# Four banks of score columns and six buffers of P: columns and values in pairs of steps, V's turned blocks spread, the division behind V's tiles

## The chip, the cores and the metric

The kernel runs on one core of one Trainium2 chip. The metric is device time in microseconds (us) of one execution. Times of single instructions come from one profiled execution of the kernel before.

## The reference

A transformer block on an input of 8 images of 32x32 tokens with 384 channels, in float32: layer norm; windowed attention (14x14 windows after padding to 42x42, 12 heads of 32 channels, relative positions added per row and per column); projection and residual; layer norm; a two-layer MLP of 1536 hidden channels with the exact GELU, and residual.

```python
attn = jnp.einsum('bqc,bkc->bqk', q * scale, k)
attn = (attn.reshape(-1, WS, WS, WS, WS) + rel_h[:, :, :, :, None] + rel_w[:, :, :, None, :]).reshape(-1, N, N)
attn = jax.nn.softmax(attn, axis=-1)
out = jnp.einsum('bqk,bkc->bqc', attn, v)
```

## The kernel before, in words

Two stages follow one another. Stage 1 does the layer norm and the attention, stage 2 the projection and the MLP; the change is in stage 1 alone.

Stage 1 runs over 24 groups: 8 images (i) times 3 groups of four heads (g). A group has two halves, n = 2g and n = 2g + 1, each of two heads (e). The halves use two slots (z = n % 2) of the operands Xs (queries, rows of relative positions, maxima) and Ks (keys). In each half TensorE computes the scores once, row by row, so that VectorE can take each query's maximum (`scores`, L291 to L315, into the two banks of ps), and a second time turned, keys in partitions (`columns`, L328 to L359, into the two banks of pt) with the maxima subtracted by a row of the operands. ScalarE takes the exponentials from pt into P (`exps`, L548), and TensorE multiplies P by V into po (`values`, L361 to L388). These matmuls write 33 rows for head 0 at partition 0 and 33 for head 1 at partition 64, so the weights are 33 columns wide ("narrow" below); all other matmuls of the stage use weights of 98 to 128 columns ("wide"; the maxima's turn, with 20, apart). A half has 12 units u (four windows, padding keys and own keys, each for two heads), taken in six steps s of two units.

The order on TensorE is written out by hand. `first` (L390) does the projections for the next group, all `scores` of both halves, and then the even half's steps; `second` (L432) does the odd half's steps. A step is two `columns`, then the `values` of the step before, then at most a few turned blocks: of the next group's relative positions (`turn_rel`, L278), of V (`turn_v`, L267) or, in g = 1 groups, of the next image's normalised tokens (`turn_x`, L221). Turned blocks go through the two banks of pa in a fixed order of uses.

VectorE's order per group is in `group` (L752): low parts of Q and K, maxima, `reciprocals` of the group before, `rel_out` (relative positions into RT), `divide` (L747, the group before's output by its sums, needs the spread reciprocals R), `v_tiles` (L682, V's turned blocks from pa into V), and in g = 1 groups `split_h`.

Two queues of transfers are issued in order. On SyncE (SP, L946) each group issues `place_q` and `place_rel` for the odd slot, the stores and loads of the relative positions, the maxima's rows, then

```python
            if g or not first:
                store(pi, pg)
            if more:
                q1, r2 = uses(n, "q1"), uses(n + 1, "R2")
                place_q(ni, 2 * ng, ((s_pf[q1[0]], q1[1] + 1),))
                place_rel(ni, 2 * ng, ((s_pf[r2[0]], r2[1] + 1),))
```

so the store of the divided output (L944, after `divide`) stands ahead of the next group's Q and RT for the even slot (L916, L927). On GpSimd (POOL, L859) the odd slot's keys (`place_k`, L850) stand behind `place_values` of the even half (L838), which waits until the store of AOn has landed. The scores of a half wait for its Q, its keys and its RT (L297 to L299).

Of the kernel before, what the change touches and what calls it, by code (L numbers as in the profile page):

```python
# [7 lines left out]
F32 = mybir.dt.float32  # L8
# [37 lines left out]
QK = ("q0", "q1", "k0", "k1")  # L46
V_USES, R_USES = ([f"{x}{k}" for k in range(3)] for x in "VR")
LN_USES = [f"L{k}" for k in range(9)]
LN_AT = (0, 2, 5, 7, 9)


def pa_uses(last):
# [38 lines left out]
def wait(eng, sem, value):  # L91

    if not isinstance(value, int) or value > 0:
        eng.wait_ge(sem, value)
# [33 lines left out]
def stage1(nc, ctx, dram, t):  # L128
# [31 lines left out]
    P, AOraw, AOn, Dn, Dr, R = (t[k] for k in ("P", "AOraw", "AOn", "Dn", "Dr", "R"))  # L160
    Mx, M2, KPH, KPL = t["Mx"], t["M2"], t["kbph"], t["kbpl"]
    Wqkv, RB, ident = t["Wqkv"], t["RB"], t["ident"]

    def next_group(i, g):
        return (i, g + 1) if g + 1 < G else (i + 1, 0)
# [45 lines left out]
    def _(pe):  # L211
# [79 lines left out]
        def scores(i, n, pairs):  # L291


            N, z = 6 * i + n, n % 2
            for w in pairs:
                if w == 0:
                    pe.wait_ge(s_q[z], 32 * (3 * i + n // 2 + 1))  # L297
                    pe.wait_ge(s_k[z], 64 * (3 * i + n // 2 + 1))
                    pe.wait_ge(s_rel[z], 32 * (3 * i + n // 2 + 1))  # L299
                if w == 4:  # L300
                    pe.wait_ge(s_kp, 2 * (N + 1))
                for e in range(2):
                    wait(pe, s_red, 12 * N + 2 * w + e - 1)
                    Qe, Ke, KP = Xs[0:127, z, e], Ks[0:127, 0, z, e], Kp[0:127, z, e]
                    if w < 4:
                        for d in range(2):
                            mm = pe.matmul(ps[0:HALF, e, 196 * d:196 * d + 196], Qe[:, AT[2 * w + d]:AT[2 * w + d] + HALF],  # L307
                                           Ke[:, 196 * w:196 * w + 196], start=True, stop=True)
                    else:
                        j = 4 + w  # L310
                        own, pad = ROWS[j], (PADR, PAD)[w - 4]
                        keys = slice(AT[j], AT[j] + own)
                        pe.matmul(ps[0:own, e, 0:own], Qe[:, keys], Ke[:, keys], start=True, stop=True)
                        mm = pe.matmul(ps[0:own, e, own:own + pad], Qe[:, keys], KP[:, 0:pad], start=True, stop=True)
                    mm.then_inc(s_s, 1)  # L315
# [12 lines left out]
        def columns(i, n, u):  # L328

            kind, e, w = UNITS[u]  # L330
            z = n % 2
            if u == 0:
                pe.wait_ge(s_md[z], 64 * (3 * i + n // 2 + 1))
                pe.wait_ge(s_t1f, min(3 * i + n // 2 + 2, G * B))
            if u == 1:
                pe.wait_ge(s_mf, 3 * i + n // 2 + 1)
            wait(pe, s_exp, 12 * (6 * i + n) + u - 1)
            bank = pt[:, u % 2]
            parts = []
            if kind == "win":  # L340
                for d in range(2):
                    parts.append((HALF, 196 * d, Ks, AT[2 * w + d], 196 * w, 196))
            elif kind == "pad":
                for d in range(2):
                    parts.append((PB, CUT * d, Kp, PH * d, FULL, CUT))
            else:
                parts.append((NR, 0, Ks, AT[8], AT[8], NR))
                parts.append((NC, NR, Ks, AT[9], AT[9], NC))
            for rows, at, keys, k0, q0, nq in parts:
                for a in range(2):  # L350
                    if keys is Ks:
                        lhs = Ks[:, a, z, e, k0:k0 + rows]
                    elif a == 0:
                        lhs = Kp[:, z, e, k0:k0 + rows]
                    else:
                        lo = KPL[:, 2 * n + e:2 * n + e + 1]
                        lhs = bass.AP(tensor=lo.tensor, offset=lo.offset, ap=[lo.ap[0], [0, rows]])
                    mm = pe.matmul(bank[0:rows, at:at + nq], lhs, Xs[:, z, e, q0:q0 + nq], start=a == 0, stop=a == 1)  # L358
            mm.then_inc(s_st, 1)  # L359

        def values(i, n, s):  # L361

            kind, _, w = UNITS[2 * s]
            N = 12 * (6 * i + n) + 2 * s
            bank = po[:, (3 * n + w // 2) % 2]
            pe.wait_ge(s_exp, N + 2)
            if s in (0, 2, 4):
                wait(pe, s_pve, 18 * i + 3 * n + s // 2 - 1)  # L370
            Vn = V[:, n % 3]
            if kind == "win":
                at = 196 * (w % 2)
                parts = [(HALF, lambda e, d=d: Vn[0:HALF, 2 * w + d, e, :], 196 * d, at, 196) for d in range(2)]
            elif kind == "pad":
                parts = [(PH, lambda e: Vp[0:PH, 2 * n + e, :], 0, 0, CUT),
                         (PH, lambda e: Vp[0:PH, 2 * n + e, :], CUT, 0, NR),
                         (PB, lambda e: Vp[0:PB, 2 * n + e, :], CUT + NR, NR, NC)]
            else:
                parts = [(NR, lambda e: Vn[0:NR, 8, e, :], 0, 0, NR), (NC, lambda e: Vn[0:NC, 9, e, :], NR, NR, NC)]  # L380
            for k, (rows, vals, p0, at, nq) in enumerate(parts):
                for e in range(2):
                    p = P[:, (2 * s + e) % 4]
                    mm = pe.matmul(bank[64 * e:64 * e + HD + 1, at:at + nq], vals(e), p[0:rows, p0:p0 + nq],  # L384
                                   start=k == 0 and kind != "own", stop=k == len(parts) - 1 and kind != "pad",
                                   skip_group_check=kind != "win")
                    if k == len(parts) - 1:
                        mm.then_inc(s_pv, 1)  # L388

        def first(i, g, last, uses):  # L390
# [29 lines left out]
            for s in range(NU // 2):  # L420
                columns(i, n, 2 * s)
                columns(i, n, 2 * s + 1)
                if s > 0:
                    values(i, n, s - 1)
                elif more:
                    qkv_part(ni, ng, n, "k1", uses, 2)
                if s == 0:
                    turn_max(i, n + 1, uses)
                if more and s >= 3:
                    turn_rel(ni, ng, s - 3, n + 1, uses)  # L430

        def second(i, g, last, uses):  # L432


            n = 2 * g + 1
            ni, ng = next_group(i, g)
            more = g < G - 1 or not last
            norm = g == 1 and not last
            for s in range(NU // 2):
                columns(i, n, 2 * s)  # L440
                columns(i, n, 2 * s + 1)
                if s == 0:
                    values(i, n - 1, NU // 2 - 1)
                else:
                    values(i, n, s - 1)
                if more and 1 <= s < 3:
                    for k in range(2 * s - 2, min(2 * s, 3)):
                        turn_v(k, n, uses)
                if norm and s >= 2:
                    for k in range(LN_AT[s - 2], LN_AT[s - 1]):  # L450
                        turn_x(i + 1, k, uses)
            values(i, n, NU // 2 - 1)

        def image(i, last):
            uses = Uses(i, last)
# [26 lines left out]
    def _(act):  # L482
# [65 lines left out]
        def exps(i, n, u):  # L548
            kind, e, w = UNITS[u]
            N = 12 * (6 * i + n)  # L550
            act.wait_ge(s_st, N + u + 1)
            wait(act, s_pv, N + u - 3)
            p, bank = P[:, u % 4], pt[:, u % 2]
            if kind == "win":
                act.activation(p[0:HALF, 0:392], bank[0:HALF, 0:392], ACT.Exp).then_inc(s_exp, 1)  # L555
            elif kind == "pad":
# [52 lines left out]
        def second(i, g, last, uses):  # L609
            n = 2 * g + 1  # L610
            norm = g == 1 and not last
            for u in range(NU):
                exps(i, n, u)
                if u == 1:
                    values_out(i, n - 1, 2)
                if u in (5, 9):
                    values_out(i, n, u // 4 - 1)
                if norm and u >= 5 and u % 2:
                    for k in range(LN_AT[u // 2 - 2], LN_AT[u // 2 - 1]):
                        scale_x(i + 1, k, uses)  # L620
            values_out(i, n, 2)
            pads(6 * i + n + 2)

        def image(i, last):
# [19 lines left out]
    def _(dve):  # L644
# [107 lines left out]
        def group(i, g, first, last, uses):  # L752
# [20 lines left out]
                normalise(i + 1)  # L773
            if more:
                rel_out(ni, ng, n + 1, uses)
            if g or not first:
                divide(pi, pg)
            if more:
                v_tiles(ni, ng, n + 1, uses)
                if norm:  # L780
                    split_h(i + 1, uses)
            if g == 0 and not last:
                statistics(i + 1)

# [611 lines left out]
def window_attention_block(nc, dram):  # L1396
    with ExitStack() as ctx:
        t = {}
        for name, shape, dt in (
# [8 lines left out]
                ("Xs", [128, 2, 2, TOK], F32R), ("Ks", [128, 2, 2, 2, TOK], F32R), ("Kp", [128, 2, 2, PAD], F32R), ("padc", [128, PAD], F32), ("kbph", [128, NH], F32R), ("kbpl", [128, NH], F32R),  # L1408
                ("V", [128, 3, NT, 2, HD + 1], F32), ("Vp", [128, NH, HD + 1], F32),
                ("Mx", [128, 2, 20], F32), ("M2", [20, 128], F32R),  # L1410
                ("P", [128, 4, 2 * CUT], F32), ("AOraw", [128, 2, TOK], F32), ("AOn", [128, TOK], F32),
                ("Dn", [128, 32], F32), ("Dr", [128, 32], F32), ("R", [128, TOK], F32)):
            t[name] = ctx.enter_context(nc.sbuf_tensor(name, shape, dt))
        for name in ("pa", "ps", "pt", "po"):
# [96 lines left out]
```

## Time and profile before

| | us |
|---|---|
| median of 3 runs | 2214.18 |
| the runs | 2209.63 to 2222.76 |
| the profiled execution, its own time | 2224.12 |
| span of the profiled execution (first to last instruction) | 2222.2 |
| TensorE busy in the span | 2051.2 (92%) |
| VectorE, ScalarE, GpSimd busy | 1134.5, 748.3, 620.4 |

The span is read in stages: stage 1 to about 1255 us, stage 2 from about 1300 us to the end. In the rows, PE is TensorE's matmuls and PEld its weight loads, DVE is VectorE, ACT ScalarE, POOL GpSimd and SPq the queue of SyncE; L358 is line 358. A busy TensorE is not one at its peak, since matmuls are pipelined and their ends are modelled: distances between starts tell more than durations.

### The profile page before, as it was taken

To read this page: it belongs to the slowest core of one execution; us is meant where nothing else is said; L and a number is where in the kernel's file an instruction comes from. 1 tells how busy PE (TensorE), PEld (TensorE's weight loads), DVE (VectorE), ACT (ScalarE), POOL (GpSimd) and SP (SyncE) were. 2 spreads that over 40 slices of the span, in tenths; PEclk is the share of its full clock that TensorE was granted. 3 is DMA by queue.
4 is the path that set the end of the run, shared out by engine and by line. 5 is a ranking of instruction groups with operands and counts; after the bars stand their busy time and mean duration, and the time that the engine had idled before them with its cause. 6 is when DMAs were issued, how large, how long until landed. Compare 5 with 4: busy or idle time off the path is not lost. (4 is left out here: it accounts for less than half of the span.)

```text
span 2222.2 us, 35413 instructions
## 1 busy us (share of the span) xinstructions
PE 2051.2 (92%) x13536; PEld 1734.9 (78%) x13536; DVE 1134.5 (51%) x2326; ACT 748.3 (34%) x1637; POOL 620.4 (28%) x965
## 2 busy tenths in 40 slices
PE   3799899998998999999998479999999999999999
PEld 2677677776776777777776369999999999999998
DVE  5355464563654645646544165544555544555553
ACT  4245454354454544544543321111111111111111
POOL 1432434334334343343332111111111111111110
PEclk9899999999999999999997689999999999999999
DMA  2656766656667675576665321111111111111000
GB/s 83 133 121 137 158 145 154 145 126 150 147 140 158 148 157 132 128 154 152 142 148 118 130 99 38 34 44 43 42 42 42 42 42 42 42 33 33 20 29 29
DMA packets 150988, 216.80 MB, mean 98 GB/s; under 512 B 79544, under 2 KB 110756, under 8 KB 150857
## 3 DMA queue, kind: packets, MB, share of 16 engines
q1 hardware_dynamic: 100728, 132.69, 22.7%
q0 software_dynamic: 50128, 82.34, 17.7%
q8 instruction: 84, 1.38, 0.3%
q14 instruction: 48, 0.39, 0.1%
HBM read 69.64 MB, written 46.79 MB: 52 GB/s over the span
## 5 line engine op out<-in xcount | busy, mean ns | idle before, releaser
L1194 PE MATMUL pY<-W,Hd 128*128 128x384 f32 x2304 | 408.7, 335 | 0.0
L1194 PEld LDWEIGHTS pY<-W,Hd 128*128 128x128 f32 x2304 | 399.9, 188 | 1.2
L1181 PE MATMUL pH<-h2T,W 128*128 128x512 f32 x1728 | 396.9, 391 | 3.7 <-DVE h2T L1286 3.7
L1181 PEld LDWEIGHTS pH<-h2T,W 128*128 128x128 f32 x1728 | 325.5, 189 | 71.3 <-issue 4.1
L238 PE MATMUL pa<-hT,Wqkv 128*128 128x512 f32 x1296 | 377.4, 417 | 2.1 <-DVE hT L679 1.6
L739 DVE TENSOR_REDUCE Mx<-ps 98x2 f32<-98x392 f32 (+2 forms) x576 | 277.2, 521 | 152.9 <-PE ps L307 126.0
L238 PEld LDWEIGHTS pa<-hT,Wqkv 128*128 128x128 f32 x1296 | 233.1, 199 | 40.6 <-issue 5.4
L1230 ACT ACTIVATE GH<-pH,lb 128x512 f32<-128x512 f32 x192 | 132.1, 688 | 374.6 <-PE pH L1181 368.2
L358 PE MATMUL pt<-Xs,Ks 128*98 128x196 f32 (+2 forms) x1920 | 236.6, 266 | 1.3 <-DMA Xs<-M 1.3
L358 PEld LDWEIGHTS pt<-Xs,Ks 128*98 128x98 f32 (+2 forms) x1920 | 200.9, 169 | 31.2 <-ACT P L555 15.9
L555 ACT ACTIVATE P<-pt 98x392 f32<-98x392 f32 x384 | 169.0, 491 | 158.1 <-PE pt L358 156.2
L384 PE MATMUL po<-P,V 98*33 98x196 f32 (+2 forms) x1920 | 193.9, 323 | 0.0
L307 PE MATMUL ps<-Ks,Xs 127*98 127x196 f32 x768 | 128.5, 281 | 60.8 <-DMA Xs<-RT 57.0
L307 PEld LDWEIGHTS ps<-Ks,Xs 127*98 127x98 f32 x768 | 104.3, 181 | 99.3 <-issue 62.0
L1294 DVE CAST Hd<-GH 128x512 fp32r<-128x512 f32 x192 | 102.2, 532 | 138.3 <-ACT GH L1230 138.3
L1332 POOL TENSOR_TENSOR X<-X,pb 128x384 f32<-128x384 f32 x64 | 80.6, 1289 | 314.4 <-DMA X<-in_x 291.1
L1223 ACT ACTIVATE GH<-pX,n2b,n2w 128x512 f32<-128x512 f32 x48 | 35.8, 776 | 367.9 <-PE pX L1172 356.8
L1296 DVE TENSOR_TENSOR Hd<-GH,Hd 128x512 fp32r<-128x512 f32 x192 | 153.0, 797 | 6.6
L1160 PE MATMUL pX<-Wp,A 128*128 128x384 f32 x576 | 108.0, 346 | 33.7 <-DMA lb<-in_lin_b 30.0
L1160 PEld LDWEIGHTS pX<-Wp,A 128*128 128x128 f32 x576 | 105.0, 196 | 34.2 <-DMA lb<-in_lin_b 30.3
L205 POOL DMA_DIRECT2D TS<-positions_rest x192 | 111.1, 603 | 68.9 <-DMA positions_rest<-TS 66.4
L384 PEld LDWEIGHTS po<-P,V 98*33 98x33 f32 (+2 forms) x1920 | 91.0, 110 | 44.0 <-issue 1.1
(129 smaller groups left out, 2358.0 us busy)
## 6 DMA issues: line engine op xcount, KB each, us to landing
Xs<-Q SPq DMA_DIRECT2D x96, 256.0 KB, 6.8
Ks<-K POOLq DMA_DIRECT2D x96, 256.0 KB, 5.2
Xs<-RT SPq DMA_DIRECT2D x96, 224.0 KB
positions_windows<-TS SPq DMA_DIRECT2D x96, 165.4 KB
Ks<-K POOLq DMA_DIRECT2D x96, 128.0 KB, 6.5
AOn<-AOraw POOLq DMA_DIRECT2D x96, 128.0 KB, 6.4
R<-sums POOLq DMA_DIRECT2D x24, 512.0 KB, 8.3
heads_out<-AOn SPq DMA_DIRECT2D x24, 512.0 KB, 5.7
```

Of the source, the lines that this page charges most:

```text
L205: pool.dma_start(dst, src).then_inc(s_rrp, 16)
L238: mm = pe.matmul(bank[:, :], Wqkv[:, a, k, col], hT[:, b, k, tok], start=(k == 0 and (a, b) == (0, 0)), stop=(k == KB - 1 and a == 1))
L307: mm = pe.matmul(ps[0:HALF, e, 196 * d:196 * d + 196], Qe[:, AT[2 * w + d]:AT[2 * w + d] + HALF], Ke[:, 196 * w:196 * w + 196], start=True ...
L358: mm = pe.matmul(bank[0:rows, at:at + nq], lhs, Xs[:, z, e, q0:q0 + nq], start=a == 0, stop=a == 1)
L384: mm = pe.matmul(bank[64 * e:64 * e + HD + 1, at:at + nq], vals(e), p[0:rows, p0:p0 + nq], start=k == 0 and kind != "own", stop=k == len(p ...
L555: act.activation(p[0:HALF, 0:392], bank[0:HALF, 0:392], ACT.Exp).then_inc(s_exp, 1)
L739: dve.tensor_reduce(dst, src, AX.X, ALU.max).then_inc(s_red, 1)
L1160: mm = pe.matmul(bank[:, 0:DIM], A[:, a, k, 128 * j:128 * j + 128], Wp[:, b, k, :], start=(k == 0 and (a, b) == (0, 0)), stop=(k == G - 1 ...
L1181: mm = pe.matmul(pH[:, m % 2], W1[:, a, k, 128 * m:128 * m + 128], hT[:, b, k], start=(k == 0 and (a, b) == (0, 0)), stop=(k == KB - 1 and ...
L1194: mm = pe.matmul(pY[:, j, 0:DIM], Hd[:, a, m, 128 * j:128 * j + 128], W2[:, b, m], start=(m == 0 and (a, b) == (0, 0)), stop=(m == FB - 1 ...
L1230: act.activation(GF[:, m % 2, :], pH[:, m % 2], ACT.Gelu, bias=t["lb1"][:, m:m + 1]).then_inc(s_gelu, 1)
L1296: dve.tensor_tensor(Hd[:, 1, m], GF[:, m % 2], Hd[:, 0, m].bitcast(F32), ALU.subtract).then_inc(s_gl, 1)
```

## The change

- The columns use four banks in turn, pt and ps, in place of two of pt; a column waits for the exponential of four units before. Scores of an even half wait until the last half's exponentials are done, and the third column waits for all maxima.
- P has six buffers in place of four.
- `first` and `second` issue the columns of two steps in a row and then values of up to two steps (at the end of `second` three). V's three turned blocks stand behind steps 1, 3 and 3 of `second`, and `turn_x` is spread over its second part; ScalarE's order follows.
- In VectorE's `group`, `divide` stands behind `v_tiles`.

The queues of SyncE and GpSimd, all sizes and the work itself stay as they are. The whole diff:

```diff
--- before.py
+++ after.py
@@ -46,7 +46,6 @@
 QK = ("q0", "q1", "k0", "k1")
 V_USES, R_USES = ([f"{x}{k}" for k in range(3)] for x in "VR")
 LN_USES = [f"L{k}" for k in range(9)]
-LN_AT = (0, 2, 5, 7, 9)
 
 
 def pa_uses(last):
@@ -161,6 +160,11 @@
     Mx, M2, KPH, KPL = t["Mx"], t["M2"], t["kbph"], t["kbpl"]
     Wqkv, RB, ident = t["Wqkv"], t["RB"], t["ident"]
 
+    def columns_bank(u):
+
+
+        return (pt if u % 4 < 2 else ps)[:, u % 2]
+
     def next_group(i, g):
         return (i, g + 1) if g + 1 < G else (i + 1, 0)
 
@@ -293,6 +297,8 @@
 
             N, z = 6 * i + n, n % 2
             for w in pairs:
+                if w == 0 and z == 0:
+                    wait(pe, s_exp, 12 * N)
                 if w == 0:
                     pe.wait_ge(s_q[z], 32 * (3 * i + n // 2 + 1))
                     pe.wait_ge(s_k[z], 64 * (3 * i + n // 2 + 1))
@@ -334,8 +340,10 @@
                 pe.wait_ge(s_t1f, min(3 * i + n // 2 + 2, G * B))
             if u == 1:
                 pe.wait_ge(s_mf, 3 * i + n // 2 + 1)
-            wait(pe, s_exp, 12 * (6 * i + n) + u - 1)
-            bank = pt[:, u % 2]
+            if u == 2:
+                pe.wait_ge(s_red, 12 * (6 * i + n + 2 - z))
+            wait(pe, s_exp, 12 * (6 * i + n) + u - 3)
+            bank = columns_bank(u)
             parts = []
             if kind == "win":
                 for d in range(2):
@@ -380,7 +388,7 @@
                 parts = [(NR, lambda e: Vn[0:NR, 8, e, :], 0, 0, NR), (NC, lambda e: Vn[0:NC, 9, e, :], NR, NR, NC)]
             for k, (rows, vals, p0, at, nq) in enumerate(parts):
                 for e in range(2):
-                    p = P[:, (2 * s + e) % 4]
+                    p = P[:, (2 * s + e) % 6]
                     mm = pe.matmul(bank[64 * e:64 * e + HD + 1, at:at + nq], vals(e), p[0:rows, p0:p0 + nq],
                                    start=k == 0 and kind != "own", stop=k == len(parts) - 1 and kind != "pad",
                                    skip_group_check=kind != "win")
@@ -420,14 +428,14 @@
             for s in range(NU // 2):
                 columns(i, n, 2 * s)
                 columns(i, n, 2 * s + 1)
-                if s > 0:
-                    values(i, n, s - 1)
-                elif more:
-                    qkv_part(ni, ng, n, "k1", uses, 2)
                 if s == 0:
+                    if more:
+                        qkv_part(ni, ng, n, "k1", uses, 2)
                     turn_max(i, n + 1, uses)
-                if more and s >= 3:
-                    turn_rel(ni, ng, s - 3, n + 1, uses)
+                for v in {1: (0,), 3: (1, 2), 5: (3, 4)}.get(s, ()):
+                    values(i, n, v)
+                    if more and v >= 2:
+                        turn_rel(ni, ng, v - 2, n + 1, uses)
 
         def second(i, g, last, uses):
 
@@ -436,20 +444,35 @@
             ni, ng = next_group(i, g)
             more = g < G - 1 or not last
             norm = g == 1 and not last
+            def turns(vs, xs):
+                if more:
+                    for k in vs:
+                        turn_v(k, n, uses)
+                if norm:
+                    for k in xs:
+                        turn_x(i + 1, k, uses)
+
             for s in range(NU // 2):
                 columns(i, n, 2 * s)
                 columns(i, n, 2 * s + 1)
-                if s == 0:
+                if s == 1:
                     values(i, n - 1, NU // 2 - 1)
-                else:
-                    values(i, n, s - 1)
-                if more and 1 <= s < 3:
-                    for k in range(2 * s - 2, min(2 * s, 3)):
-                        turn_v(k, n, uses)
-                if norm and s >= 2:
-                    for k in range(LN_AT[s - 2], LN_AT[s - 1]):
-                        turn_x(i + 1, k, uses)
-            values(i, n, NU // 2 - 1)
+                    values(i, n, 0)
+                    turns((0,), ())
+                if s == 3:
+                    turns((1,), ())
+                    values(i, n, 1)
+                    turns((2,), (0,))
+                    values(i, n, 2)
+                    turns((), (1,))
+                if s == 4:
+                    turns((), (2,))
+                if s == 5:
+                    turns((), (3,))
+                    for v in (3, 4, 5):
+                        values(i, n, v)
+                        turns((), (v + 1,))
+            turns((), (7, 8))
 
         def image(i, last):
             uses = Uses(i, last)
@@ -549,8 +572,8 @@
             kind, e, w = UNITS[u]
             N = 12 * (6 * i + n)
             act.wait_ge(s_st, N + u + 1)
-            wait(act, s_pv, N + u - 3)
-            p, bank = P[:, u % 4], pt[:, u % 2]
+            wait(act, s_pv, N + u - 5)
+            p, bank = P[:, u % 6], columns_bank(u)
             if kind == "win":
                 act.activation(p[0:HALF, 0:392], bank[0:HALF, 0:392], ACT.Exp).then_inc(s_exp, 1)
             elif kind == "pad":
@@ -609,16 +632,24 @@
         def second(i, g, last, uses):
             n = 2 * g + 1
             norm = g == 1 and not last
+            scaled = {7: (0, 1), 9: (2,), 11: (3, 4)}
             for u in range(NU):
                 exps(i, n, u)
-                if u == 1:
+                if u == 3:
                     values_out(i, n - 1, 2)
-                if u in (5, 9):
-                    values_out(i, n, u // 4 - 1)
-                if norm and u >= 5 and u % 2:
-                    for k in range(LN_AT[u // 2 - 2], LN_AT[u // 2 - 1]):
+                if u == 7:
+                    values_out(i, n, 0)
+                if norm:
+                    for k in scaled.get(u, ()):
                         scale_x(i + 1, k, uses)
+            values_out(i, n, 1)
+            if norm:
+                for k in (5, 6):
+                    scale_x(i + 1, k, uses)
             values_out(i, n, 2)
+            if norm:
+                for k in (7, 8):
+                    scale_x(i + 1, k, uses)
             pads(6 * i + n + 2)
 
         def image(i, last):
@@ -773,12 +804,12 @@
                 normalise(i + 1)
             if more:
                 rel_out(ni, ng, n + 1, uses)
+            if more:
+                v_tiles(ni, ng, n + 1, uses)
             if g or not first:
                 divide(pi, pg)
-            if more:
-                v_tiles(ni, ng, n + 1, uses)
-                if norm:
-                    split_h(i + 1, uses)
+            if norm:
+                split_h(i + 1, uses)
             if g == 0 and not last:
                 statistics(i + 1)
 
@@ -1408,7 +1439,7 @@
                 ("Xs", [128, 2, 2, TOK], F32R), ("Ks", [128, 2, 2, 2, TOK], F32R), ("Kp", [128, 2, 2, PAD], F32R), ("padc", [128, PAD], F32), ("kbph", [128, NH], F32R), ("kbpl", [128, NH], F32R),
                 ("V", [128, 3, NT, 2, HD + 1], F32), ("Vp", [128, NH, HD + 1], F32),
                 ("Mx", [128, 2, 20], F32), ("M2", [20, 128], F32R),
-                ("P", [128, 4, 2 * CUT], F32), ("AOraw", [128, 2, TOK], F32), ("AOn", [128, TOK], F32),
+                ("P", [128, 6, 2 * CUT], F32), ("AOraw", [128, 2, TOK], F32), ("AOn", [128, TOK], F32),
                 ("Dn", [128, 32], F32), ("Dr", [128, 32], F32), ("R", [128, TOK], F32)):
             t[name] = ctx.enter_context(nc.sbuf_tensor(name, shape, dt))
         for name in ("pa", "ps", "pt", "po"):
```

## Rows read from the trace of the kernel before

**Rows 1.** Busy time of each engine in one stretch (windows), three groups long.

```profile
core 0: us, PE busy (x) PEld busy (x) DVE busy (x) ACT busy (x) POOL busy (x), PEclk, DMA share, GB/s
506.00:651.00 145.00, 136.08 (x1076) 107.18 (x1072) 77.82 (x179) 68.33 (x167) 57.73 (x101) 0.96 0.65 146
```

**Rows 2.** The waits, stage 1 (who waited for whom: us in total, times, longest).

```profile
DVE AOn L750 <- DMA R<-sums: 18.6, 8, 9.4
...
PE ps L307 <- DMA Xs<-RT: 57.0, 19, 8.7
...
SPq L944 <- DVE AOn L750: 205.8, 23, 10.8
```

**Rows 3.** Timeline of TensorE, even half of a g = 1 group (start, duration, instructions).

```profile
593.10 0.89 PE L358 MATMUL pt<-Xs,Ks 128*98 128x196 f32 x8
593.83 0.88 PE L238 MATMUL pa<-hT,Wqkv 128*128 128x512 f32 x3
...
596.27 0.98 PE L358 MATMUL pt<-Xs,Ks 128*98 128x196 f32 x8
597.17 0.86 PE L384 MATMUL po<-P,V 98*33 98x196 f32 x8
597.96 0.97 PE L358 MATMUL pt<-Xs,Ks 128*98 128x196 f32 x8
```

**Rows 4.** Timeline of all engines, from a g = 0 group's odd half to the next scores.

```profile
705.37 0.97 PE L358 MATMUL pt<-Xs,Ks 128*98 128x196 f32 x8
...
707.68 1.22 DVE L750 TENSOR_TENSOR AOn<-AOn,R 128x1024 f32<-128x1024 f32 x1 [1.18 <-DMA R<-sums]
...
708.49 0.83 PEld L274 LDWEIGHTS pa<-ident,VT 128*98 128x98 f32 x8 [0.31 <-issue]
...
708.93 0.41 SPq L944 DMA_DIRECT2D heads_out<-AOn  x1
...
709.46 3.47 SPq L916 DMA_DIRECT2D Xs<-Q  x2
...
711.02 0.43 PE L274 MATMUL pa<-ident,VT 128*112 128x128 f32 x2
...
711.49 0.62 DVE L697 COPY V<-pa 112x64 f32<-112x64 f32 x4 [0.83 <-PE pa L274]
...
716.27 1.00 POOL L838 DMA_DIRECT2D AOn<-AOraw  x2 [7.31 <-ACT AOraw L571]
...
721.05 0.57 PE L307 MATMUL ps<-Ks,Xs 127*98 127x196 f32 x4 [0.19 <-DMA Xs<-RT]
```

**Rows 5.** Windows over the same hand-over.

```profile
709.00:716.00 7.00, 7.00 (x68) 5.28 (x67) 5.93 (x17) 4.36 (x12) 0.00 (x0) 1.00 0.99 230
716.00:721.00 5.00, 4.86 (x35) 3.55 (x31) 2.07 (x14) 2.05 (x7) 4.73 (x10) 1.00 0.92 220
721.00:731.00 10.00, 9.90 (x66) 8.44 (x67) 6.58 (x14) 2.94 (x7) 1.89 (x4) 1.00 0.96 186
```

**Rows 6.** Transfers by issuing line (count, KB each, median us from issue to landing).

```profile
Xs<-Q SPq DMA_DIRECT2D x96, 256.0 KB, 6.8
Ks<-K POOLq DMA_DIRECT2D x96, 256.0 KB, 5.2
Xs<-RT SPq DMA_DIRECT2D x96, 224.0 KB
...
Ks<-K POOLq DMA_DIRECT2D x96, 128.0 KB, 6.5
...
heads_out<-AOn SPq DMA_DIRECT2D x24, 512.0 KB, 5.7
```

**Rows 7.** Timeline of TensorE: odd scores and first columns, g = 0 and g = 1.

```profile
540.00 0.95 PE L307 MATMUL ps<-Ks,Xs 127*98 127x196 f32 x4 [6.72 <-DMA Xs<-RT]
...
548.74 0.90 PE L358 MATMUL pt<-Xs,Ks 128*98 128x196 f32 x8
...
586.60 0.58 PE L307 MATMUL ps<-Ks,Xs 127*98 127x196 f32 x4
```

**Rows 8.** Window behind the wait of 6.72 us (columns as in rows 1).

```profile
540.00:546.00 6.00, 6.00 (x23) 5.10 (x24) 3.12 (x6) 0.00 (x0) 0.00 (x0) 0.54 0.36 124
```

**Rows 9.** The turned blocks of the normalised tokens (groups by line).

```profile
L227 PE MATMUL pa<-ident,X 98*128 98x98 f32 (+1 forms) x240 | 34.3, 277 | 40.5 <-DVE X L665 34.3 <-ACT HF L495 3.4 <-DVE V L697 2.6
```

## The prediction

> **What bounds the kernel now.** I read the profile by stages first. In three groups of stage 1 TensorE is busy for 136.08 of 145 us while no other engine passes 78 [rows 1]: the stage is TensorE's, and what the change can win must come out of TensorE's own order of work. Then the waits: TensorE's only large one in the stage is the scores' for RT, 57.0 us in 19 places [rows 2]. So the reader looks for two things, time lost inside the busy stretches, and what decides when RT lands.
>
> Inside the busy stretches the timeline shows it. Eight matmuls of two columns take 0.73 us from start to start where wide work follows and precedes (593.10 to 593.83), but 0.90 between two narrow blocks of values (596.27 to 597.17) [rows 3]. Each block of values thus costs its wide neighbour 0.17 us, for entering and leaving together. On its own side it loses between nothing and as much again; I take 0.11, the middle and a little, so 0.28 a block (bounds 0.17 and 0.34).
>
> RT for the even slot lands late because of the queue ahead of it: SP stands 205.8 us, 23 times, before the store of the divided output until `divide` is done, while `divide` waits for its spread reciprocals only 8 times [rows 2]. Behind that store stand Q and RT of the next group. One hand-over, from a g = 0 group to the next: odd columns begin at 705.37, `divide` at 707.68, the store is issued at 708.93, Q at 709.46, and the scores are released by RT at 721.05, after a wait of 0.19 [rows 4]. TensorE's path from the odd columns to those scores is therefore 721.05 - 0.19 - 705.37 = 15.5 us, and RT arrives just then. Meanwhile the DMA engines are full: 0.99, 0.92 and 0.96 at 186 to 230 GB/s from the store on [rows 5].
>
> **The change part by part.**
>
> *Pairs of steps.* Before, `first` has five blocks of values, `second` six, or seven where turned blocks of tokens part the last two. After, `first` has four (the turned block between steps 3 and 4 parts them), `second` four, or six with the tokens. That saves 3 blocks in 16 groups, 2 in the 7 with tokens and 5 in the last: 48 + 14 + 5 = 67 blocks, 67 x 0.28 = **-19 us** (bounds -11 and -23). Four banks and six buffers make this possible and cost nothing by themselves: a step of columns and values lasts 597.96 - 596.27 = 1.69 us [rows 3], and in it nothing waits for an exponential that one more step of distance would free. The new waits for ps (scores for the last half's exponentials, the third column for all maxima) stand behind five parts of a projection and behind the maxima's turn, which waits for the same maxima already; their price is 0.
>
> *V's blocks and the division.* Here the change moves something that others wait for. `divide` may now start only behind V's last tile, and that block is turned behind the values of step 1, in step 3. From the first odd column: four columns and the way into values, 4 x 0.365 + 0.17 = 1.63; two blocks of values, the own keys of the last half and step 0, 1.4 (under twice the 0.79 from 597.17 to 597.96); four turned blocks 0.42 (0.83 for eight); columns again 1.63; turned blocks 0.42; values 0.79; and from the last turn to VectorE's copy being done 711.49 + 0.62 - 711.02 = 1.1 [rows 3, 4]. The sum is 7.4 us, against 2.3 for `divide` now. The store is then issued at 7.4 + 1.25 (707.68 to 708.93) = 8.65 us, some 5 us later than now [rows 4]. On SP the store, two transfers of Q and two of RT are moved with it; POOL's `place_values`, which waits for the store's landing (7.31 us at 716.27), and the odd slot's keys behind it move too.
>
> How long is it from the store to RT? Now 708.93 to 721.0, 12.1 us. The three carry 512 + 2 x 256 + 2 x 224 = 1472 KB, 1507 kB [rows 6]; in this stretch the engines moved 7 x 230 + 5 x 220 = 2710 kB [rows 5], the rest being the keys of the even slot (768 KB, 786 kB) and 417 kB of what comes next. After the change the keys go ahead, into time that the store has left free. So the ends are 6.6 us (1507 kB alone at 230) and 12.1 (as now); I take (1507 + 417) / 230 = 8.4, since the keys have a cover of their own and the others have not. RT then lands 8.65 + 8.4 = 17.05 us behind the first odd column (ends 15.2 and 20.75). TensorE is there after 15.5 less two saved blocks, 14.95: it waits 2.1 us (ends 0.25 and 5.8).
>
> A wait also costs clock. After the wait of 6.72 us the granted clock is 0.54, the lower of the two levels (1.2 GHz) for nearly all of the next 6 us [rows 8], and the stretch from odd scores to columns takes 548.74 - 540.00 = 8.74 us, against 593.10 - 586.60 = 6.50 without a wait [rows 3, 7]: 2.2 us. For 2.1 us I take 0.7, in proportion (ends 0 and 2.2). So 2.8 us at the 8 hand-overs out of g = 0 groups and the last g = 1 group: **+22 us**.
>
> Into g = 0 groups (7 hand-overs) the wait stands mostly at the odd half's scores, 6.72 us in the one shown [rows 7], for an RT that goes last through full engines. What counts is how much later that burst ends: the store is 5.1 us later, the keys fill 786 / 230 = 3.4 of it, so 1.7 are lost (ends 0 and 5.1); and the two blocks saved ahead of the wait, 0.55, are swallowed. 7 x 2.25 = **+16 us**.
>
> Out of g = 1 groups with tokens (7) TensorE has more to do: 34.3 us of turned tokens in eight images, 4.3 each [rows 9], so it comes at 14.95 + 0.28 + 4.3 = 19.5, behind RT's 17.05: 0 (at the high end 1.2). V's tiles no longer wait behind a late R, but nobody waits long for them: 0.
>
> The sum is -19 + 22 + 16 = **+19 us**. The profiled execution took 2224.1 (span 2222.2), 9.9 above the median of the runs shown; on the median it is 2214.2 + 19 = 2233.
>
> **The rivals.**
>
> *The transfers fit* (other side: faster). The mechanism is RT's landing at the even scores; it decides at 14.95 us, that is at 6.3 us from the store. At 6.6 the wait is 0.25 and the clock stays; nothing is lost at the end of the burst. -19 + 8 x 0.25 + 7 x 0.55 = -13: 2201 us. For it: the engines would find the store with the keys already gone. Against it: engines at 0.92 to 0.99 and 12.1 us now [rows 4, 5]. The Trainium skill, DMA: Bandwidth & Descriptors (Anatomy of one DMA), fits a transfer at 2.0 us plus bytes over 436 GB/s; by that 1507 kB land in an estimated 5.5 us and this rival would hold. The rows contradict it under load: 230 GB/s at a share of 0.99 [rows 5].
>
> *The transfers move as a whole.* If the store's 5 us go through to everything, RT lands at 20.75: 8 x (5.8 + 2.2) = 64, into g = 0 groups 7 x 5.65 = 40, behind tokens 7 x 1.2 = 8, and -19: +93, 2307 us. For it: no later divide is in the trace that landed sooner. Against it: the keys' bytes must go somewhere earlier.
>
> *The drained blocks don't pay* (the change doesn't do what it says). If the saved entries and exits are covered by waits for the exponentials, the -19 shrinks to a quarter, -5: 2247 us. Against it: TensorE's waits for ScalarE in the stage are not among its large ones.
>
> **How the numbers follow.** A measurement of this kernel can tell about 0.5% (11 us) from no change. Forecast 0.47; fit 0.25; as a whole 0.16; don't pay 0.12. Within the forecast the ends of the block price, of RT's way and of the clock spread it over some 2212 to 2260, and a quarter of it is below 2225; the lower part of that and the slow part of the fitting transfers make "same". Faster 0.24, same 0.20, slower 0.56. The range leaves out the far parts of the first two rivals: 2192 to 2285; the forecast's own is 2212 to 2260.
>
> **What would show it.** Right: fewer changes between columns and values, two steps of columns in 1.46 us and a little; `divide` some 7 us behind the first odd column; SP's waits for `divide` longer than 205.8 us by about 5 per group; waits of the even scores for RT in groups of g = 1 and g = 0, about 2 us, with a lower granted clock where longer. Wrong: SP's waits longer but the even scores not waiting (the transfers fit), or `divide` no later than now. The prediction fails if RT lands within 6.3 us of the store, or if TensorE finds a new wait in the columns, for the exponentials or the maxima.

## The result, and the profile after

The changed kernel takes 2294.11 us (median; 2284.75 to 2298.59) against 2214.25 for the kernel before: a ratio of 1.0352, interval 1.0326 to 1.0378, so some 80 us slower. 2233 was predicted, with 2192 to 2285 as the range: the sign is right, and the size is too small by a factor of four. The profiled execution took 2298.59 us, with a span of 2296.6 (before 2222.2).

The waits of stage 1, after (who waited for whom: us in total, times, longest). They answer to [rows 2]:

```profile
SPq L975 <- DVE AOn L781: 338.7, 24, 18.7
...
DVE Mx L770 <- PE ps L313: 213.8, 106, 13.1
...
PE ps L313 <- DMA Xs<-RT: 115.0, 28, 10.6
```

L975 is the store, L781 the division, L313 the scores, L366 the columns. SP stands 14.1 us each time before the store, where it stood 8.9: the 5 us more that the prediction asked for. TensorE's wait for RT went from 57.0 us in 19 places to 115.0 in 28, and VectorE's maxima wait behind it. Taken apart by place, the even scores' part rose from 14.6 us to 91.9, and the odd scores' part fell from 42.4 to 23.1. So the reader looks at one hand-over (the stretch from a group's odd columns to the next group's even scores), the same one as in [rows 4], from group 12 to 13. Timeline of all engines (start, duration, instructions):

```profile
743.43 0.97 PE L366 MATMUL pt<-Xs,Ks 128*98 128x196 f32 x8
743.60 0.55 POOL L881 DMA_DIRECT2D Ks<-K  x1 [7.56 <-issue]
...
744.24 0.89 PE L366 MATMUL ps<-Xs,Ks 128*98 128x196 f32 x8
...
749.53 0.43 PE L278 MATMUL pa<-ident,VT 128*112 128x128 f32 x2
...
749.99 0.62 DVE L728 COPY V<-pa 112x64 f32<-112x64 f32 x4 [0.39 <-PE pa L278]
750.53 1.21 DVE L781 TENSOR_TENSOR AOn<-AOn,R 128x1024 f32<-128x1024 f32 x1
...
751.77 0.40 SPq L975 DMA_DIRECT2D heads_out<-AOn  x1
...
752.28 1.26 SPq L947 DMA_DIRECT2D Xs<-Q  x2
...
753.64 3.30 SPq L958 DMA_DIRECT2D Xs<-RT  x2
...
755.11 1.00 POOL L869 DMA_DIRECT2D AOn<-AOraw  x2 [9.36 <-ACT AOraw L598]
...
756.79 0.56 POOL L881 DMA_DIRECT2D Ks<-K  x1
...
756.98 2.27 SPq L947 DMA_DIRECT2D Xs<-Q  x2
...
759.30 6.04 SPq L958 DMA_DIRECT2D Xs<-RT  x2
...
763.71 0.95 PE L313 MATMUL ps<-Ks,Xs 127*98 127x196 f32 x4 [5.40 <-DMA Xs<-RT]
```

Two steps of columns now follow one another, in two banks (743.43 and 744.24). The odd columns begin at 743.43, the division at 750.53 (7.1 us later; 7.4 was predicted), the store is issued 8.3 us behind them (8.65). Then come the 11.9 us from the store to the scores at 763.71 that the prediction took as 8.4. TensorE is ready 5.40 us earlier, at 14.9 (14.95). The windows over the same stretch show why (columns as in [rows 1]); they answer to [rows 5]:

```profile
751.70:756.00 4.30, 4.30 (x43) 3.45 (x43) 4.30 (x11) 2.95 (x11) 0.89 (x2) 1.00 0.83 203
756.00:760.00 4.00, 2.32 (x10) 1.51 (x9) 1.87 (x13) 0.69 (x1) 4.00 (x9) 1.00 0.93 214
760.00:764.00 4.00, 0.29 (x2) 0.32 (x3) 0.00 (x0) 0.00 (x0) 0.61 (x1) 0.84 0.96 199
764.00:774.00 10.00, 9.96 (x54) 8.77 (x54) 5.59 (x11) 2.99 (x6) 1.12 (x2) 0.72 0.76 169
```

The engines are nearly as full as before. What passed from the store's issue to the scores can be told by queue: q1 carries SyncE's transfers, q0 GpSimd's (packets, MB, share of the engines). Before, 708.93 to 721.05:

```profile
q1 hardware_dynamic: 655, 1.80, 59.8%
q0 software_dynamic: 315, 0.91, 35.2%
```

After, 751.77 to 763.71:

```profile
q1 hardware_dynamic: 632, 1.72, 62.1%
q0 software_dynamic: 270, 0.74, 29.2%
```

Some 2460 kB pass in 11.9 us (206 GB/s; before 225): 1507 of the store, Q and RT, some 210 of SP's next transfers, and 740 of GpSimd's. The timeline names the others: POOL's placed values and odd keys from 755.11 on, and SP's own Q and RT of the odd half from 756.98 on. The keys of the even slot did go ahead, as predicted: they were issued from 743.60 on and had landed at 750.45. The store then landed sooner, and POOL, whose `place_values` waits for just that, followed 3.3 us behind the store's issue instead of 7.3 [rows 4]. So GpSimd's queue fills the stretch almost as before (0.74 MB for 0.91), with other transfers. The median of the store's landing says the same (issues: KB, us to landing), against 5.7 in [rows 6]:

```profile
heads_out<-AOn SPq DMA_DIRECT2D x24, 512.0 KB, 2.8
```

By the fit of the Trainium skill, DMA: Bandwidth & Descriptors (Anatomy of one DMA), for one transfer that GpSimd issues, 512 KB take an estimated 3.2 us. The row above, of a store that SyncE issues, comes near it. The prediction's estimate of 5.5 took the store, Q and RT as one transfer by the same fit, and the trace has 11.9.

Behind the wait the granted clock is lower, 0.84 and then 0.72 of full speed: on average between the two levels (1.2 and 2.4 GHz). Group 13's odd scores start 13.8 us behind its even ones, though no odd score waits for RT there and TensorE is busy for 9.96 of the 10 us from 764.00 on. Where nothing waits and the clock is 1.00 (group 14) it is 11.3: so 2.5 us go with the clock.

Summed by group (starts in TensorE's timeline, the 24 groups counted from 0), the groups 1 to 22 take 78.3 us more. 76.1 of it lies between the first odd column and the next even scores: +31.4 in the seven hand-overs out of g = 0, +28.0 in the seven out of g = 2, +16.7 in the eight out of g = 1.

### The profile page after: what moved, and what is told of

Same layout as the page of the kernel before. It is cut to its first block and busy times, and to the rows that moved or that the text cites. A ratio compares the mean times of both kernels' runs of the same rounds, so it can differ in the third digit from the quotient of the medians.

```text
span 2296.6 us, 35458 instructions
## 1 busy us (share of the span) xinstructions
PE 2055.8 (90%) x13536; PEld 1753.7 (76%) x13536; DVE 1136.2 (49%) x2326; ACT 741.2 (32%) x1637; POOL 626.0 (27%) x965
## 5 line engine op out<-in xcount | busy, mean ns | idle before, releaser
L313 PE MATMUL ps<-Ks,Xs 127*98 127x196 f32 x768 | 135.5, 292 | 119.2 <-DMA Xs<-RT 115.0
L313 PEld LDWEIGHTS ps<-Ks,Xs 127*98 127x98 f32 x768 | 108.0, 191 | 161.2 <-issue 125.1
L392 PE MATMUL po<-P,V 98*33 98x196 f32 (+2 forms) x1920 | 187.0, 325 | 0.0
L1191 PE MATMUL pX<-Wp,A 128*128 128x384 f32 x576 | 105.8, 341 | 35.3 <-DMA lb<-in_lin_b 30.7
L366 PE MATMUL ps<-Xs,Ks 128*98 128x196 f32 (+2 forms) x1152 | 136.9, 262 | 0.0
L578 ACT ACTIVATE P<-pt 98x392 f32<-98x392 f32 x192 | 85.3, 494 | 145.9 <-PE pt L366 145.8
L869 POOL DMA_DIRECT2D AOn<-AOraw x96 | 50.5, 548 | 288.4 <-ACT AOraw L598 146.0
L392 PEld LDWEIGHTS po<-P,V 98*33 98x33 f32 (+2 forms) x1920 | 96.4, 112 | 41.9 <-ACT P L578 5.0
L366 PEld LDWEIGHTS ps<-Xs,Ks 128*98 128x98 f32 (+2 forms) x1152 | 124.8, 174 | 3.2
```

Source lines behind the costliest of these rows:

```text
L1191: mm = pe.matmul(bank[:, 0:DIM], A[:, a, k, 128 * j:128 * j + 128], Wp[:, b, k, :], start=(k == 0 and (a, b) == (0, 0)), stop=(k == G - 1 ...
```

## The experiments

Theory A (the quoted expectations call the theories by letters) is that all of the loss comes from the order of SP's queue: the loads of Q and RT stand behind a store that now waits for the late division, and RT decides the scores. Its rivals: the pairs of columns and values bring the loss or add to it; the late division itself costs, wherever the loads stand. A further question, within theory A, is whether GpSimd's transfers, released earlier, lengthen RT's way.

| run | division | Q and RT | ratio (interval) | us |
|---|---|---|---|---|
| after | late | behind the store | 1.0352 (1.0326 to 1.0378) | 2294.11 |
| e1, after | early | behind the store | 0.9954 (0.9921 to 0.9986) | 2207.76 |
| e2, before | late | behind the store | 1.0317 (1.0293 to 1.0341) | 2289.0 |
| e3, after | late | ahead of it | 0.9857 (0.9826 to 0.9887) | 2185.76 |
| e4, before | early | ahead of it | 0.9978 (0.9955 to 1.0002) | 2213.06 |
| e6, after | early | ahead of it | 0.9875 (0.9836 to 0.9915) | 2189.35 |
| e5, after, POOL held | late | behind the store | 1.0179 (1.0141 to 1.0218) | 2255.1 |
| e7, e3 and late reciprocals | late | ahead of it | 1.0024 (1.0003 to 1.0045) | 2221.91 |
| e8, e6 and late reciprocals | early | ahead of it | 1.0235 (1.0192 to 1.0277) | 2267.29 |

Each ratio is against the kernel before, run on the same chip: 2214.25 for the changed kernel, 2215.69 for e1 to e4, 2217.14 for e5 to e8. "Late" is behind V's tiles, "early" ahead of them.

**e1: the division back ahead of V's tiles, all else as changed.**

```diff
+            if g or not first:
+                divide(pi, pg)
             if more:
                 v_tiles(ni, ng, n + 1, uses)
-            if g or not first:
-                divide(pi, pg)
```

> The kernel after the change with one thing undone: VectorE divides ahead of V's tiles again. Theory A (the whole loss is the late division, which holds the store and behind it Q and RT on SP): the store goes out about 2.3 to 3 us behind the first odd column instead of 8.3, RT lands about 14 us behind it, TensorE's wait for RT falls from 115 us to about 60, and what stays of the change is its saving: 11 to 23 us below the kernel before, 2191 to 2203 us. Theory B (the pairs of steps and the new buffers lose by themselves, through exponentials or turned blocks): clearly above the kernel before, 2230 us or more.

The waits of e1, stage 1:

```profile
SPq L975 <- DVE AOn L781: 228.4, 23, 12.9
...
PE ps L313 <- DMA Xs<-RT: 57.8, 21, 10.9
...
DVE AOn L781 <- DMA R<-sums: 42.1, 17, 9.6
```

The division moved back takes 86 us away, and the wait for RT is what it was before (57.0). The rest of the change is then worth 8 us, less than the 11 to 23 expected. One reason is in the waits: `divide` now waits 42.1 us in 17 places for its spread reciprocals (18.6 in 8 before [rows 2]), so the store goes out 3.5 to 4.8 us behind the first odd column on average, not 2.3 to 3. TensorE's saving ahead of a wait for RT then only lengthens that wait; this last step is argued, not shown alone.

**e2: the kernel before with the late division alone.**

```diff
-            if g or not first:
-                divide(pi, pg)
             if more:
                 v_tiles(ni, ng, n + 1, uses)
-                if norm:
-                    split_h(i + 1, uses)
+            if g or not first:
+                divide(pi, pg)
+            if norm:
+                split_h(i + 1, uses)
```

> The kernel before with one thing done: VectorE divides behind V's tiles. V's last tile is copied 6.7 us behind the first odd column there, so the store goes out at about 8 us. Theory A: the loss of the change comes back without its saving, 80 plus 11 to 23: 2305 to 2318 us, with TensorE's wait for RT at 115 us or more. Theory B: no more than 2235 us, since the two RT loads would mostly be covered.

```profile
SPq L944 <- DVE AOn L750: 329.0, 24, 17.8
...
PE ps L307 <- DMA Xs<-RT: 99.2, 28, 10.1
```

Lower than the 2305 to 2318 expected, but 73 us slower than before by that move alone. With e1 this settles where the loss is. And since the changed kernel, which has the 67 blocks fewer, is no faster than e2, their saving doesn't show in its time; part of that may be that its store goes out 0.4 us later than e2's (8.3 against 7.9 us behind the first odd column).

**e3: the changed kernel, with SP issuing Q and RT ahead of the store.**

```diff
             max_rows(sp, n + 1)
-            if g or not first:
-                store(pi, pg)
             if more:
...
                 place_rel(ni, 2 * ng, ((s_pf[r2[0]], r2[1] + 1),))
+            if g or not first:
+                store(pi, pg)
```

> The kernel after the change with SP's order turned: the even slot's Q and RT are issued ahead of the store, so that they wait for the late division no more; the division stays behind V's tiles. Theory A: RT lands some 8 to 12 us behind the first odd column, no even score waits for it, and the time is 2180 to 2203 us. Rival C (it is the number of bytes in the burst around the hand-over that counts, not their order on SP): the odd half's RT lands as late as in the changed kernel and the time stays above 2240 us.

The timeline of the same hand-over in e3:

```profile
686.07 1.26 SPq L947 DMA_DIRECT2D Xs<-Q  x2
...
688.28 0.97 PE L366 MATMUL pt<-Xs,Ks 128*98 128x196 f32 x8
...
689.44 2.76 SPq L958 DMA_DIRECT2D Xs<-RT  x2
...
695.38 1.21 DVE L781 TENSOR_TENSOR AOn<-AOn,R 128x1024 f32<-128x1024 f32 x1
...
696.62 0.41 SPq L975 DMA_DIRECT2D heads_out<-AOn  x1
...
703.00 0.53 PE L313 MATMUL ps<-Ks,Xs 127*98 127x196 f32 x4
```

Its waits:

```profile
SPq L975 <- DVE AOn L781: 91.3, 24, 11.1
...
PE ps L313 <- DMA Xs<-RT: 9.7, 2, 8.7
```

The division is as late as in the changed kernel (7.1 us behind the first odd column) and TensorE doesn't wait for it, only the store does: RT is issued 7.2 us ahead of the store, and the scores follow 14.7 us behind the first odd column with no wait. The kernel is 1.4% faster than the one before. Thus the late division costs nothing that shows once the loads stand ahead of the store, and the rivals that charge the loss to the pairs fall.

**e4: the same order of SP in the kernel before** (the same edit).

> The kernel before with SP's order turned alone: the even slot's Q and RT ahead of the store. Theory A: the even scores' waits and lower clocks go, the odd ones of g = 0 groups (4 to 7 us each) stay or shrink by a part of the store's 512 KB: 2190 to 2210 us. If the store ahead of Q and RT cost nothing before, 2209 to 2220 us.

```profile
DVE Dr L745 <- DMA Dn<-AOraw: 84.9, 21, 22.5
...
PE ps L307 <- DVE Mx L739: 16.7, 15, 4.2
PE ps L307 <- DMA Xs<-RT: 14.6, 4, 11.2
```

RT is on time here too, and yet nothing measurable is won; this was expected faster. The wait moves: VectorE stands 84.9 us for the sums before its reciprocals (62.9 in the kernel before), and the scores wait for the maxima that are queued behind. So the order of SP alone isn't e3's gain. Against e4, e3 is 27 us faster; e6, which has the division early as e4 has, is 24 us faster than e4 (by the ratios 23). This is what the pairs, the six buffers and V's spread blocks are worth together once RT doesn't decide; the prediction's -19 (bounds -11 and -23) lies near it. A g = 2 group without waits shows the block's price: 44.2 us in the kernel before, 43.2 to 43.3 in e3, for 3 blocks: 0.3 each, where 0.28 was taken.

**e5: POOL holds `place_values`, and all that is queued behind it, until RT has landed** (the changed kernel otherwise).

```diff
                 place_k(ni, 2 * ng, ((s_pf[k1[0]], k1[1] + 1),))
+                waits(pool, (s_rel[0], 32 * (3 * ni + ng + 1)))
             place_values(i, n)
```

> The kernel after the change, with GpSimd's queue held back: it waits for the even slot's RT to land before it places the even half's values and the odd slot's keys. It measures what lies between the store and RT. Theory D (the odd half's keys and values, issued 5 us into the burst, fill the place that the even slot's keys had before): from the store to RT 7 to 8.5 us in place of 11 to 12, TensorE's wait for RT at the even scores shrinks by 3 us each, to 60 to 90 us in all; the time is 2250 to 2285 us, since the odd slot's keys and values now come later. Theory E (store, Q and RT need 11 to 12 us by themselves): from the store to RT as before, 2294 us or more.

The timeline of its hand-over (first odd column at 726.79):

```profile
735.13 0.40 SPq L976 DMA_DIRECT2D heads_out<-AOn  x1
...
737.01 3.37 SPq L959 DMA_DIRECT2D Xs<-RT  x2
740.42 1.23 SPq L948 DMA_DIRECT2D Xs<-Q  x2
...
744.56 0.59 PE L313 MATMUL ps<-Ks,Xs 127*98 127x196 f32 x4 [2.88 <-DMA Xs<-RT]
744.60 1.01 POOL L869 DMA_DIRECT2D AOn<-AOraw  x2 [15.48 <-DMA Xs<-RT]
```

Its waits and windows:

```profile
POOL AOn L869 <- DMA Xs<-RT: 354.9, 20, 20.8
...
PE ps L313 <- DMA Xs<-RT: 60.3, 16, 10.2
```

```profile
735.00:739.00 4.00, 4.00 (x43) 3.20 (x42) 4.00 (x10) 2.86 (x11) 0.00 (x0) 1.00 0.76 200
739.00:744.00 5.00, 2.68 (x12) 1.82 (x10) 2.23 (x14) 0.84 (x2) 0.00 (x0) 1.00 0.95 200
```

From the store to the scores it is 9.4 us, not 11.9: GpSimd's transfers make 2.5 us of it here. Over the seven hand-overs out of g = 0 it is 9.6 us on average for 11.7, over the seven out of g = 2 9.7 for 11.1. The time and the wait came out as expected; the way of RT lies between the two theories (7 to 8.5, or 11 to 12). Even with POOL silent, some 1890 kB pass at 201 GB/s in the 9.4 us: the store, Q and RT and the start of the odd half's Q and RT. These are the bytes that the prediction counted (1924 kB), at a lower rate than its 230. The Trainium skill, DMA: Bandwidth & Descriptors (Issuing engines are not separate DMA queues), says that transfers issued by different engines end on the same DMA engines and interleave; this run agrees, with 2.5 us.

**e6: e3 with the division early as well** (the edits of e1 and e3).

> The kernel after the change with both: the division ahead of V's tiles and Q and RT ahead of the store. Theory A: once the loads do not stand behind the store, the place of the division decides nothing: within 8 us of the kernel with the loads first alone, 2178 to 2194 us. If the late division also costs elsewhere (the store's landing, the values and the odd keys behind it), 10 to 25 us less than that kernel.

```profile
PE ps L313 <- DMA Xs<-RT: 10.9, 2, 8.8
...
DVE AOn L781 <- DMA R<-sums: 47.7, 16, 10.2
```

Its interval covers e3's ratio: no effect of the division's place can be told here, in either direction, though the division waits 47.7 us for R in e6 and 13.9 in e3.

**e7 and e8: the reciprocals later on VectorE**, behind the low part of K and most of the odd maxima, on e3 and on e6. In e3, the g = 0 groups from group 3 on still take 10.3 us on average from the odd scores to the first columns, the others 6.4, and VectorE stands 57.6 us, 17 times, for the sums before its reciprocals; this was to tell whether the place of the reciprocals is why.

```diff
             maxima(i, n, range(1, 6))
-            if g or not first:
-                reciprocals(pi, pg)
             maxima(i, n + 1, range(0, 5))
...
                 q_k_lo(ni, ng, n, "k0", uses)
+            if g or not first:
+                reciprocals(pi, pg)
             maxima(i, n + 1, range(5, 6))
```

> The kernel after the change with Q and RT ahead of the store, and VectorE takes the reciprocals behind the odd half's maxima of the first five pairs. With the loads first, g = 0 groups still last 48 to 51 us where g = 2 groups last 43, with 6 us more between the odd scores and the columns. Theory F (VectorE stands at the reciprocals, for the sums that land late behind the next image's load, and the odd maxima behind them hold TensorE): g = 0 groups fall to 44 to 46 us and the time to 2145 to 2168 us. If the odd scores of these groups wait for something else, no change: 2180 to 2192 us.

> The same with the division ahead of V's tiles again: by theory A within 8 us of the kernel with the reciprocals late, by the other reading 10 us or more apart.

The waits of e7:

```profile
SPq L970 <- DVE Dr L776: 146.0, 24, 16.4
...
DVE Dr L776 <- DMA Dn<-AOraw: 14.0, 1, 14.0
```

and of e8:

```profile
DVE AOn L781 <- DMA R<-sums: 119.6, 21, 10.8
...
PE pa L278 <- DVE V L724: 49.0, 13, 7.7
```

e7 is 1.0024 and not faster: VectorE's wait is nearly gone (14.0 us for 57.6), and yet the g = 0 groups take 10.6 us from the odd scores to the first columns. The theory fell. The traces show what the first columns of six of these groups do wait for, the landing of the maxima's rows (Xs<-M), which GpSimd issues behind the loads of the next image; in e3, then in e7:

```profile
PE pt L366 <- DMA Xs<-M: 17.6, 6, 3.5
```

```profile
PE pt L366 <- DMA Xs<-M: 24.4, 6, 5.5
```

No run moves these rows, so what that order costs isn't measured. Where e7's 36 us over e3 come from isn't shown either: SP now stands 146.0 us (30.7 in e3) before sending the sums out, L970, with the later loads queued behind. e8 was expected within 8 us of e7 and is 45 us slower: the reciprocals are late, the division waits 21 times for them to be spread, and ahead of V's tiles it holds V's copies, for which TensorE waits 49.0 us. This is the case in which dividing behind V's tiles pays, 45 us; with the reciprocals early, in e3 and e6, no difference can be told.

## Why the prediction was right or wrong

- **What bounds the stage** held where the loads stand behind the store: TensorE's wait for RT at the even scores grew by 77.3 us (14.6 to 91.9) where the groups 1 to 22 grew by 78.3 in all. With the loads ahead of the store other waits decide (e4, e7, e8).
- **The division's place** held: 7.1 us for 7.4, the store at 8.3 for 8.65, TensorE ready at 14.9 for 14.95.
- **"How long is it from the store to RT?" is the step that failed.** It took (1507 + 417) / 230 = 8.4 us, on the ground that the keys "go ahead, into time that the store has left free", while nothing else would take their room. Measured are 11.9 us here (9.6 to 12.7 in the groups 1 to 22); the even scores start 17.9 to 22.3 us behind the first odd column, where RT was to come at 17.05. The bytes account for it: at the measured 206 GB/s, 1924 kB would take 9.3, so 0.9 us is the rate and 2.6 are some 540 kB more. Beside the store, Q and RT the prediction had 417 kB in all; the trace has 210 of SP's and 740 of GpSimd's. The prediction named `place_values` as waiting for the store's landing, and did not ask when that landing would come once the keys were gone: it came at 2.8 us instead of 5.7, and what waits for it ran into Q and RT. e5, with GpSimd held, shows 2.5 us for its part; why the engines moved some 200 GB/s and not 230 stays open. The high end, 12.1, had the right size for another reason, the keys; so had the rival "the transfers move as a whole" (RT at 20.75, 2307 us), which came nearest at 0.16 and not by the mechanism that it named.
- **The hand-overs** were therefore under-sized: out of g = 0 and the last g = 1 group, +22 was predicted and 31.4 + 6.9 = +38.3 came (the last one went from 13.8 to 20.7 us). Into g = 0 groups the +16 was put mostly on the odd scores; those stayed nearly as they were (+2.1 from even to odd scores, over seven groups), and +28.0 came ahead of the even scores. Out of g = 1 with tokens 0 was predicted, as TensorE at 19.5 would find RT; it came to +9.7 over the seven. Waits for RT are 3.8 us of that, in four places; in three of these hand-overs more than before the granted clock was 0.87 to 0.93, and the rest is not taken apart.
- **The clock term** was too small, and yet added little. From even to odd scores the eight g = 1 groups took 103.5 us in sum, with no odd score waiting for RT, and 90.2 in e3: 1.7 each, where 0.7 was taken. But the kernel before took 101.7 there, since five of its odd scores waited for their RT. So no more than 1.8 us came on top.
- **The saved blocks**: the price was right, 0.3 for 0.28, and 24 to 27 us show for the whole edit where RT doesn't decide. The prediction let the blocks saved ahead of a wait be swallowed only where it expected RT to decide; in the changed kernel even scores wait for RT in 19 of the 23 hand-overs, and no saving shows in its time (e2 against the changed kernel).
- **The rivals**: "the drained blocks don't pay" falls with e3 and e6 against e4, "the transfers fit" with the 11.9 us.

## What to carry to other kernels

Before costing a late store, look at what stands behind it on its queue: here two lines of issue order were worth 108 us with the late division (2294.11 to 2185.76) and the saving on TensorE could only be seen after that. When one transfer leaves a full stretch, ask which transfer waits for what now ends sooner, since here it took the room. And a saving on an engine ahead of a wait that decides is not a gain: the engine only waits longer.

## What the runs showed of the hardware

The store of 512 KB landed in 2.8 us in the hand-over of the changed kernel, where the engines had a share of 0.72 until then and GpSimd's queue moved nothing, and in 6.8 us in that of [rows 4], with a share of 0.98 and 0.67 MB of GpSimd's beside it. SP's issue of two RT transfers lasted 3.30 us in the hand-over and 6.04 for the odd half behind it, where the engines' share was 0.83 to 0.96; the Q pair ahead of them took 1.26, and in e3 the RT pair 2.76, at a share of 0.90. So in the changed kernel RT's issue ended 5.2 us behind the store's start (753.64 + 3.30 - 751.77), part of the 11.9; in e5, with much the same 5.2, RT was there 2.5 us sooner. With a share above 0.9 the engines moved 199 and 214 GB/s in the windows here, and 230 and 220 in [rows 5].
